# Adaptive-norm attention and expert block on eight cores: order and pieces of the first loads, and table loads written out

### Which function is being tuned?

```python
def _L0_attn_ref(X, W_qkv, W_out):            # 16 heads of 64, model width 128
    qkv = (X @ W_qkv).reshape(b, s, h, d, 3)
    q, k, v = (qkv[..., 0], qkv[..., 1], qkv[..., 2])
    scores = jnp.einsum('bqhd,bkhd->bhqk', q, k) / scale
    weights = jax.nn.softmax(scores, axis=-1)
    attn = jnp.einsum('bhqk,bkhd->bqhd', weights, v)
    return attn.reshape(b, s, h * d) @ W_out

x = L0_attn_X                                  # (1, 2048, 128)
mod = (_silu(L0_c) @ L0_wmod).reshape(L0_c.shape[0], 6, 1, -1)
sa, ca, ga, sb, cb, gb = (mod[:, 0], mod[:, 1], mod[:, 2], mod[:, 3], mod[:, 4], mod[:, 5])
ga = (2 * (ga >= 0) - 1) * jnp.maximum(jnp.abs(ga), 0.25)
gb = (2 * (gb >= 0) - 1) * jnp.maximum(jnp.abs(gb), 0.25)
h = _layernorm(x, axis=-1) * (1 + ca) + sa
x = x + ga * _L0_attn_ref(h, L0_attn_W_qkv, L0_attn_W_out)
h = _layernorm(x, axis=-1) * (1 + cb) + sb
x = x + gb * _L0_ffn_ref(h, ...)               # 8 experts, top 2, silu(h W1) * (h W2) W3
```

### What was edited?

SyncE issues the first chunk of tokens ahead of c and of wmod. The key weights and the query weights each come in three pieces (pair 0 of 64 KB, pairs 1 to 3, pairs 4 to 7) instead of two halves, with three semaphores; pair 0 of each stands between the chunks of tokens, the other pieces behind all four chunks. TensorE waits for the second pieces where it first reads them. ScalarE's three table loads are written out: for silu before the wait for c, for logarithm and exponential before the waits ahead of the first roots, for silu again behind the last root.

```diff
--- before.py
+++ after.py
@@ -175,7 +175,7 @@
 
         c_in, x_in = sem("c_in"), [sem(f"x_in{n}") for n in range(KEY_CHUNKS)]
         wmod_in = [sem("wmod_in0"), sem("wmod_in1")]
-        wk_in, wq_in = [sem("wk_in0"), sem("wk_in1")], [sem("wq_in0"), sem("wq_in1")]
+        wk_in, wq_in = ([sem(f"{w}_in{n}") for n in range(3)] for w in ("wk", "wq"))
         wv_in, wout_in = sem("wv_in"), sem("wout_in")
         wg_in, ffn_in = sem("wg_in"), sem("ffn_in")
         consts = sem("consts")
@@ -373,20 +373,32 @@
 
         @block.sync
         def _(sp):
+            half = GROUPS // 2
+            pairs_in = [slice(0, 1), slice(1, half), slice(half, GROUPS)]
+
+            def rows_in(n):
+                sp.dma_start(x[:, 4 * n:4 * n + 4, :], X[:, 4 * n:4 * n + 4, :]).then_inc(x_in[n], 16)
+
+            def wk_pairs(n):
+                cols = slice(P * pairs_in[n].start, P * pairs_in[n].stop)
+                sp.dma_start(wk[:, cols], WK[:, cols]).then_inc(wk_in[n], 16)
+
+            def wq_pairs(n):
+                sp.dma_start(wq_t[:, pairs_in[n], :], WQ_T[:, pairs_in[n], :]).then_inc(wq_in[n], 16)
+
+            rows_in(0)
             sp.dma_start(silu_c[:, 0:1], C).then_inc(c_in, 16)
             sp.dma_start(wmod[:, 0:2 * P], WMOD[:, 0:2 * P]).then_inc(wmod_in[0], 16)
-            half_heads, half_groups = HEADS * DH // 2, GROUPS // 2
-            wk_half = [slice(half_heads * n, half_heads * (n + 1)) for n in range(2)]
-            wq_half = [slice(half_groups * n, half_groups * (n + 1)) for n in range(2)]
-            sp.dma_start(x[:, 0:4, :], X[:, 0:4, :]).then_inc(x_in[0], 16)
-            sp.dma_start(wk[:, wk_half[0]], WK[:, wk_half[0]]).then_inc(wk_in[0], 16)
-            for n in (1, 2):
-                sp.dma_start(x[:, 4 * n:4 * n + 4, :], X[:, 4 * n:4 * n + 4, :]).then_inc(x_in[n], 16)
-            sp.dma_start(wq_t[:, wq_half[0], :], WQ_T[:, wq_half[0], :]).then_inc(wq_in[0], 16)
-            sp.dma_start(x[:, 12:16, :], X[:, 12:16, :]).then_inc(x_in[3], 16)
+            wk_pairs(0)
+            rows_in(1)
+            wq_pairs(0)
+            rows_in(2)
+            rows_in(3)
+            wk_pairs(1)
+            wq_pairs(1)
             sp.dma_start(wmod[:, 2 * P:6 * P], WMOD[:, 2 * P:6 * P]).then_inc(wmod_in[1], 16)
-            sp.dma_start(wk[:, wk_half[1]], WK[:, wk_half[1]]).then_inc(wk_in[1], 16)
-            sp.dma_start(wq_t[:, wq_half[1], :], WQ_T[:, wq_half[1], :]).then_inc(wq_in[1], 16)
+            wk_pairs(2)
+            wq_pairs(2)
             sp.dma_start(wv[:, :], WV).then_inc(wv_in, 16)
             sp.wait_ge(consts, CONST_WOUT)
             for h in range(2):
@@ -516,6 +528,7 @@
         @block.scalar
         def _(act):
 
+            act.preload_act_table_set("silu_and_others")
             act.wait_ge(c_in, 16)
             act.activation(silu_c[:, 1:2], silu_c[:, 0:1], ACT.Silu).then_inc(silu_c_ok, 1)
             act.wait_ge(silu_c_ok, 1)
@@ -562,6 +575,7 @@
                 inverse_root(n + 1, slice(4 * n, 4 * n + 4))
 
 
+            act.preload_act_table_set("natural_log_exp_and_others")
             act.wait_ge(consts, CONST_EPS)
             chunk_root(0)
             act.wait_ge(zeroed, 1)
@@ -1113,6 +1128,7 @@
             for t in range(QT):
                 ins = pe.transpose(bank[:, P * t:P * (t + 1)], z_own[:, t, :], ident[:, :])
             ins.then_inc(filled, 1)
+            pe.wait_ge(wk_in[1], 16)
             scaled_weights(fill("bk0"), range(1, 4), wk, cmat_k).then_inc(filled, 1)
 
             def turn_tokens(n):
@@ -1131,6 +1147,7 @@
             pe.wait_ge(consts, 6)
             turn_tokens(0)
             bank = fill("m0")
+            pe.wait_ge(wq_in[1], 16)
             pe.wait_ge(act_took, act_takes.index("bk0") + 1)
             query_key_weights(bank, range(1, 2)).then_inc(filled, 1)
             turn_tokens(1)
@@ -1205,7 +1222,7 @@
                     wait_m(work[1] // 2)
                     ins = queries(bank, work[1])
                 elif work[0] == "bk":
-                    pe.wait_ge(wk_in[1], 16)
+                    pe.wait_ge(wk_in[2], 16)
                     ins = scaled_weights(bank, range(4 * work[1], 4 * work[1] + 4), wk, cmat_k)
                 elif work[0] == "bv":
                     pe.wait_ge(cmat_ok, 1)
@@ -1213,7 +1230,7 @@
                     ins = scaled_weights(bank, range(4 * work[1], 4 * work[1] + 4), wv, cmat_v)
                 elif work[0] == "m":
                     wait_taken(("bk", 1))
-                    pe.wait_ge(wq_in[1], 16)
+                    pe.wait_ge(wq_in[2], 16)
                     ins = query_key_weights(bank, range(2 * work[1], 2 * work[1] + 2))
                 elif work[0] == "vo":
```

### What did one profiled run look like?

How to read it: one execution, slowest core, us unless ns; L and a number is a source line. 1 busy time by engine, 2 the same in 40 slices (tenths; PEclk the granted TensorE clock), 3 DMA queues, 4 the chain that set the end, 5 groups by cost and what they waited for, 6 DMA issues and landing times.

```text
span 287.1 us, 5083 instructions; the slowest of 8 cores (285.2 to 287.1 us)
## 1 busy us (share of the span) xinstructions
PE 266.7 (93%) x1427; PEld 226.3 (79%) x1427; DVE 208.2 (72%) x384; ACT 177.6 (62%) x226; POOL 86.4 (30%) x113
## 2 busy tenths in 40 slices
PE   1297999999999999999999999999999999998986
PEld 1184789988878888888888888888888889996766
DVE  2489766577787678877888788889888554576871
ACT  3377656456665676666655766665666677655661
POOL 5059584780000000000000599999500000000210
PEclk9999999999999999999999999999999999999999
DMA  5960000000000000000019200000000000000000
GB/s 60 340 96 1 2 0 2 0 4 0 0 2 1 0 2 1 0 2 0 0 25 324 94 0 3 0 0 2 1 0 2 1 0 2 0 3 0 0 5 19
DMA packets 3587, 7.16 MB, mean 25 GB/s; under 512 B 588, under 2 KB 1896, under 8 KB 3176
## 3 DMA queue, kind: packets, MB, share of 16 engines
q1 hardware_dynamic: 3560, 6.84, 8.9%
HBM read 6.69 MB, written 0.13 MB: 24 GB/s over the span
## 4 chain that ended last, share of the span: by engine, by line
PE 84%; DVE 5%; issue 3%; ACT 3%; DMA 2%; SPq 0%; POOL 0%; DVEq 0%; ACTq 0%; POOLq 0%
PE psum L1162 10%; PE psum L1297 10%; PE psum L1296 10%; PE psum L1298 10%; PE psum L1328 10%; PE psum L1329 10%; PE psum L1338 10%; DMA x<-x_dram 2%; PE psum L1236 2%; PE psum L1093 2%; DVE max_parts L827 1%; PE psum L1224 1%; PE psum L1081 1%; PE psum L1087 1%; PE psum L1413 1%
## 5 line engine op out<-in xcount | busy, mean ns | idle before, releaser
L827 DVE TENSOR_REDUCE max_parts<-psum 128x1 f32<-128x512 f32 x128 | 86.7, 689 | 33.8 <-PE psum L1162 31.0
L653 ACT ACTIVATE probs<-psum 128x1024 f32<-128x1024 f32 x63 | 64.7, 1027 | 64.2 <-PE psum L1298 62.8
L356 DVE TENSOR_TENSOR p_low<-probs,p_high 128x1024 fp32r<-128x1024 f32 x58 | 74.6, 1286 | 10.3 <-ACT p_high L658 9.5
L658 ACT CAST p_high<-probs 128x1024 fp32r<-128x1024 f32 x63 | 66.2, 1050 | 8.8
L1296 PE MATMUL psum<-q_high,zt_high 128*128 128x512 f32 (+1 forms) x160 | 59.8, 373 | 0.0
L1297 PE MATMUL psum<-q_low,zt_high 128*128 128x512 f32 (+1 forms) x160 | 55.7, 348 | 0.0
L1298 PE MATMUL psum<-q_high,zt_low 128*128 128x512 f32 (+1 forms) x160 | 55.6, 348 | 0.0
L1328 PE MATMUL psum<-p_high,zv_high 128*128 128x512 f32 (+1 forms) x160 | 53.4, 347 | 0.0
L1329 PE MATMUL psum<-p_high,zv_low 128*128 128x512 f32 (+1 forms) x160 | 53.4, 347 | 0.0
L1162 PE MATMUL psum<-zt_high,q_high 128*128 128x512 f32 x128 | 50.8, 401 | 1.6 <-DVE max_parts L827 1.3
L1338 PE MATMUL psum<-p_low,zv_high 128*128 128x512 f32 (+1 forms) x160 | 40.4, 350 | 0.0
(11 more groups left out here) (146 smaller groups left out, 286.5 us busy)
## 6 DMA issues: line engine op xcount, KB each, us to landing
w<-w_dram SPq DMA_DIRECT2D x3, 1024.0 KB, 10.6
x<-x_dram SPq DMA_DIRECT2D x4, 256.0 KB, 7.6
wk<-wk_dram SPq DMA_DIRECT2D x2, 256.0 KB, 7.4
wq_t<-wq_t_dram SPq DMA_DIRECT2D x2, 256.0 KB, 8.0
wv<-wv_dram SPq DMA_DIRECT2D x1, 512.0 KB, 10.3
wout_pairs<-wout_dram SPq DMA_DIRECT2D x2, 256.0 KB, 10.1
wmod<-wmod_dram SPq DMA_DIRECT2D x1, 256.0 KB, 7.4
wmod<-wmod_dram SPq DMA_DIRECT2D x1, 128.0 KB, 3.3
```

What stands on the lines that cost most here:

```text
L356: engine.tensor_tensor(p_low[:, s % SLOTS, :], probs[:, s % 2, :], p_high[:, s % SLOTS, :].bitcast(F32), ALU.subtract).then_inc(low_ok[by], 1)
L653: act.activation(probs[:, s % 2, :], psum[:, SCORE + 2 * (s % 2):SCORE + 2 * (s % 2) + 2, :] .rearrange("p a n -> p (a n)"), ACT.Exp, scal ...
L658: act.copy(p_high[:, s % SLOTS, :], probs[:, s % 2, :]).then_inc(high_ok, 1)
L827: dve.tensor_reduce(max_parts[:, g % 2, n:n + 1], aux_bank(work), AX_X, ALU.max).then_inc(aux_taken, 1)
```

### How fast was the old version?

| | us |
|---|---|
| median of 3 runs | 288.47 (288.45 to 288.57) |
| the profiled execution's own time | 288.64 |
| its span on the slowest core (core 0) | 287.1 |
| spans of the eight cores | 285.2 to 287.1 |
| busy, core 0: TensorE / VectorE / ScalarE / GpSimd | 266.7 / 208.2 / 177.6 / 86.4 |
| issue to landing: c, 0.5 KB | 2.3 |
| issue to landing: first part of wmod, 128 KB | 3.3 |
| issue to landing: x, four of 256 KB, median | 7.6 |
| issue to landing: wk, two of 256 KB | 7.4 |

### What happened to the run time?

Change in run time: -0.52%.

The changed kernel takes 0.9948 times as long as the kernel before (95% interval 0.9934 to 0.9962), 1.5 us of 288.45 us less; its median is 287.14 us (median before in the same comparison 288.45 us). The profiled execution took 286.95 us. The median is over five executions, one of them of 321.01 us in which cores 0 to 3 had a lower clock (0.82 to 0.86); the ratio leaves that one out.

The account below looks back on a forecast made before the run. The start's chain of waits was taken as the bound; 1.28 us (table load) and some 1 us (earlier tokens) couldn't all be kept, as chunk 1 limits the gain to 1.7 us: 286.8 us, between 285.8 and 288.1.

Parts of the forecast that it names:

- A lead in the start reaches the end: From the start to the end: a lead at the start is worth about its full size, as TensorE-bound steps take it over.
- What the start waits for: Start: the chain of waits runs from the first tokens' load through statistics on VectorE and roots on ScalarE to the turned tokens.
- The table load of logarithm and exponential hidden, worth 1.28 us: ScalarE at the first roots: written ahead of the wait for the means, the load is hidden, 1.28 us off the path.
- The first chunk of tokens (chunk 0) earlier by some 1 us: Loads at the start: issued first, the tokens no longer stand behind c and 128 KB of wmod, some 1 us more.
- The second chunk of tokens (chunk 1) as the bound: VectorE's roots of chunk 0: chunk 1 lands at 10.0 to 10.3, refining from about 10.9 instead of 12.6, gaining 1.7 us.
- The smaller pieces of weights carry their part: Loads ahead of chunk 1: 448 KB instead of 640 KB, putting its landing on the slowest core at 10.0 to 10.3.
- The other side, c and wmod held up by the tokens: Modulation chain: c and wmod behind 256 KB land at about 9.2, roots begin at 11.5, 288.1 us; no change had 0.15.
- The pieces of weights all in time: Weight loads: every piece is there before it is needed; no size given.
- The table load at the experts worth nothing: ScalarE behind the last root: the load already begins right there with no idle time, so writing it out gives nothing.

### Why was the prediction right, and which of its steps were wrong?

Forecast were 286.8 us (285.8 to 288.1) and faster at 0.80; measured were 287.14 us and a ratio of 0.9948 (0.9934 to 0.9962). The main cause of the 1.5 us is the new order and the smaller pieces of the loads: with them alone, all table loads automatic, the kernel took 0.9965 (0.9952 to 0.9978) of the time before, 1.0 us less. The three table loads by hand alone, with the loads in the old order, gave 0.9973 (0.9964 to 0.9983), 0.8 us less. Together the two give less than their sum.

In the new order the tables by hand add the remaining 0.5 us, and it comes from the silu table loaded ahead of c. With the table of logarithm and exponential put back behind its wait the ratio stayed at 0.9946 (0.9934 to 0.9958). With only the silu load put back behind c it was 0.9958 (0.9940 to 0.9976), which doesn't decide; but on cores 4 to 7, all at the full clock, the slowest took 1.2 us less than before, against 1.1 us with all tables automatic and 1.6 us with only the logarithm's table put back (each against the kernel before on the same chip).

- **A lead in the start reaches the end: right. What the start waits for: right for the kernel before alone.** The prediction had the chain run from the first tokens over their statistics to the roots. In the changed kernel the means wait for ScalarE instead, on seven of eight cores: its modulation chain starts when wmod lands (on one of them when the silu of c is done), at 5.21 to 6.39, and the table load and the logarithm stand behind it. The lead itself was kept: the first refining of the roots (VectorE's first step on what ScalarE's logarithm and exponential gave) began at 12.62 on the slowest core before and at 10.74 at the latest after, the first exponential of the steps at 30.96 and 29.37 on the slowest cores, and their spans are 287.1 and 285.4 us.
- **The table load of logarithm and exponential hidden, worth 1.28 us: wrong.** It was read from one core of the old order, on which ScalarE had stood idle for 3.21 us waiting for the means. With chunk 0 there at 5.13 the means of the slowest core are ready at 6.49, while ScalarE comes out of the modulation chain at 8.46 only; the load runs from 8.48 to 9.76 on the path, and VectorE waits 2.96 us for the roots. Written by hand or left behind the wait, the load starts 0.02 us after the modulation chain ends, and the kernel takes the same time (0.9948 and 0.9946). In the old order it does get hidden: with the three loads by hand there it was over at 8.95 on the slowest core, before the means at 11.17. The step that failed took a wait of the kernel before and counted it as still there after another part of the same change had removed it. The Trainium skill's page "ScalarE: Activation LUTs", section "What ACT_TABLE_LOAD costs", puts a switch of tables at about 1283 ns for the load and about 1380 ns more for a drain. The trace agrees on the load, 1.28 us, and shows no drain behind it: the load begins at 8.48 and the logarithm at 9.77. The measurement decides: a switch here is 1.28 us long.
- **The first chunk of tokens (chunk 0) earlier by some 1 us: far too small.** It was there at 5.4 to 9.2 on the cores before and at 4.5 to 5.1 after, 4.1 us earlier at the latest. The estimate counted c and the 128 KB of wmod ahead of it (0.9 us of issues), and no more; the landings of the same load on the eight cores, 5.4 to 9.2, show that more than the bytes ahead decided there. What decided, the traffic issued right behind it for one, wasn't isolated.
- **The second chunk of tokens (chunk 1) as the bound: right in time, wrong in what bounds.** VectorE refines the roots of chunk 0 only once chunk 1 is there. Forecast were its landing at 10.0 to 10.3 and refining from 10.9 on the slowest core. VectorE went on behind chunk 1 at 10.12 at the latest, and the refining began at 10.47 on that core and at 10.74 on the last. But on the core with the longest span chunk 1 was there by 7.14, and on seven of eight cores VectorE was waiting for the roots of ScalarE when the refining began (0.64 to 3.04 us), for chunk 1 on one core only. The gain counted on the table load and the too small lead of chunk 0 didn't enter the total, which went by chunk 1 alone. That ScalarE's chain ends at about the moment forecast for chunk 1 is luck, and so in part is the total.
- **The smaller pieces of weights carry their part.** The argument that chunk 1 has 448 KB ahead of it instead of 640 KB is borne out. With the weights in halves again, all else as changed, chunk 1 held VectorE until 11.30 at the latest instead of 10.12, and the ratio was 0.9984 (0.9971 to 0.9997). Only chunk 0 moved to the front in the kernel before gave 0.9990 (0.9979 to 1.0002), though that chunk was there by 5.12 on every core. Its mean core did get 0.7 us faster, but its slowest core stood 1.2 us above the median core instead of 0.5 us. The first chunk's early landing is worth little to the metric while the second chunk or the modulation chain is late on one core.
- **The other side, c and wmod held up by the tokens: real, and the path now, but smaller.** Feared was a landing of both at about 9.2. In the changed kernel silu began at 4.78 to 5.28 instead of 4.40 to 5.04, and the wmod matmuls at 5.21 to 6.39 instead of 4.75 to 5.53, released by wmod on six of the seven cores on which ScalarE's roots came last. So the chain that ends last in the start began up to 0.9 us later than before, with the silu table there already. The feared case itself was reckoned without the table load that stands behind the modulation chain in program order, 1.28 us that its price leaves out. With chunk 0 moved to the front in the kernel before and nothing else changed, one core got c at 7.01 and refined from 12.99, with 287.5 us the slowest span of that execution: the feared case, on one core.
- **The pieces of weights all in time: wrong on the slowest core.** On core 6 the second piece of the key weights held TensorE for 0.33 us (on core 1 for 0.21 us):

```profile
4.80 8.62 DMA wk<-wk_dram
...
13.55 1.62 PE psum L1096 x6
```

  These are pieces of its chain that ended last (start, length, what). From them on TensorE has hardly a gap until the first maxima; the first exponential comes at 29.37, where the next latest core has 29.05. The size of this loss on the metric wasn't measured by a run of its own.
- **The table load at the experts worth nothing, right.** On core 6 it began 0.02 us after the last root in the kernel before and 0.03 us after it in the changed one, here:

```profile
260.62 0.20 ACT L571 ACTIVATE rstd<-log_var 128x1 f32<-128x1 f32 x1
260.85 1.28 ACT L723 ACT_TABLE_LOAD   x1
```

### What carries over to other kernels?

A table load moved ahead of a wait saves its time only if its engine is idle there in the changed kernel, not in the one before; where one change has two parts, work out each one's slack with the other already in place. When several transfers are needed one after the other, bring the second one forward too: here the first chunk alone gave 0.10% with an interval that reaches over 1, the full order 0.35%. Read the start from all cores, since their landings differ by microseconds (5.4 to 9.2 for the same load) and the slowest core makes the time.

### What did the runs show of the hardware?

- The same 256 KB load, third in the order and issued at 1.96, was there at 5.37 on one core and at 9.20 on another; as the first in the order, issued at 1.05, it was there at 4.50 to 5.13 on all eight, and at 5.76 at the latest over all the runs that issue it first.
- A small transfer's place decides more than its size here: the 0.5 KB of c took 2.3 us from issue to landing as the first (core 0), and silu, with its table ready, began 3.3 to 3.8 us after c's issue at 1.51 behind 256 KB of tokens. On one core of the kernel with only chunk 0 moved c landed 5.5 us after its issue, 1.9 us behind the tokens. The Trainium skill's page "DMA: Bandwidth & Descriptors", section "Queues, rings and completion order", says that each DMA engine takes its descriptors in ring order, and that a later one may still finish its write before an earlier one. The trace of the changed kernel agrees with the first: on every core the silu of c began 0.15 to 0.28 us after the first statistics (4.85 and 4.69 on core 0), so c landed right behind the tokens issued ahead of it. No run here shows the single engines.
